# Two-layer cross-attention block on eight cores: the projections of sequence 1's queries and the split of its second context are moved in the hand-written order

## The chip, the cores and the metric

The kernel runs on all eight cores of one Trainium2 chip. Each core works on two of the sixteen sequences, with the same program and no traffic between cores. The metric is the device time of one execution in microseconds, that of the slowest core; the median of three runs is quoted.

## The reference

```python
def block(x, ctx):                      # x, ctx: (16, 256, 256)
    def mha(xq, xkv, Wq, Wk, Wv, Wo, causal):   # 16 heads of 16, all with biases
        scores = q @ k.T / sqrt(16)     # causal mask in the first layer
        return softmax(scores) @ v @ Wo
    n = layernorm(x)
    h = mha(n, n, ..., causal=True)     # layer A: self-attention
    x = x + mha(h, ctx, ..., causal=False)      # layer B: keys and values from the context
    n = layernorm(x)
    top, at = top_k(n @ W_gate + b_gate, 2)     # 8 experts, two with their scores as weights
    return x + sum_e w[e] * (relu(n @ W1[e] + b1[e]) @ W2[e] + b2[e])
```

All products are in float32. The kernel makes them of float32r matmuls with a high and a low part of each operand, so that a product is three matmuls (high by high, high by low, low by high).

## The kernel before

A core handles `B = 2` sequences of 256 positions in two attention layers, A and B, and then the experts. A pair of layer and sequence is a unit: 0 and 1 are layer A, 2 and 3 layer B.

**Order.** Nothing is scheduled at run time but by semaphores: every engine goes in its own order through the same list of ticks, from -19 to 102. `S_START` gives the tick of a unit half's first score pair (`scores`, line 973: two matmuls of one head into `s_bank`), one head a tick: heads 0 to 7 at ticks 0 to 7, 8 to 15 at 9 to 16, those of unit 1 (16 to 31) from 17 and 25. `T_START` does so for the shifted pairs (`shifted`, line 986, into `t_bank`): the same product again, transposed, with the row maximum subtracted by an extra row of the operand; 0 to 7 at ticks 13 to 20, 8 to 15 from 22, and so on. Behind a score pair VectorE takes the row maxima (`row_max`, lines 641 and 644). When the eight maxima of a unit half are there, TensorE transposes them (job `mt`, line 953), ScalarE copies the row out of PSUM and issues a small DMA that puts it into `stack_q` (`maxima`, line 507); the shifted pairs wait for that DMA. Behind a shifted pair ScalarE takes the exponent (`exponent`, line 500) and GpSimd masks it (line 472). `values` (line 1007) multiplies four heads at a time with the values.

**Jobs.** `JOBS_AT` puts the other products at ticks of TensorE: `xt` (transposed normalised input), `q1`, `k1`, `v1` (projections of layer A; of `q1` and `k1` the numbers 0 and 1 are the halves of sequence 0, 2 and 3 those of sequence 1), `k2`, `v2`, `q2` of layer B, `mt`, `hd`, `ot` (heads back into order), `wo`, `w1`, `w2`. Each job takes the next of three PSUM banks and waits until the job before it in that bank is evacuated. Evacuations stand on ScalarE (high part) and then VectorE (low part) at the job's tick, or a tick later for jobs in `LATE`; within a tick ScalarE does exponent, heads copy, evacuations, weight splits, context split, in that order.

**Weights.** Weights come in pairs by DMA (`LOADS_AT`, `load_weights` on SP) into four places, then ScalarE copies the high half (`weight_high`, line 489) and VectorE or GpSimd (those in `POOL_SPLITS`) subtracts to get the low half, at the ticks of `SPLITS_AT`. A load waits for the low halves of the pair that had its place. Weights 0 to 5 are those of attention, 6 to 21 those of the experts. Two places of attention weights are used again: `WO2` (weight 5) goes where `WQ1` was, and `weight_high` says so:

```python
for later, name, count in ((WK2, "k1", 2 * B), (WV2, "v1", B), (WO2, "q1", 2 * B)):
    if WEIGHTS[n] == ("att", later):
        act.wait_ge(done[name], count)
```

**Context.** `ctx_raw`, both contexts as loaded, lies in `prob` (the exponents' tile) until it is split into `act_t` by ScalarE and GpSimd, at `CTX_SPLIT`; `act_t[q]` holds the layer A input of the sequence before, so this waits until `q1`, `k1` and `v1` of it are done. `fold_raw` lies in `prob` too, for the job `fold`.

**Queries.** `q1` is evacuated into `staging_q`, and SP copies that in four DMAs a sequence to `stack_q` (`fill_queries`, line 362); both sequences of layer A share `staging_q`, so ScalarE waits for the DMAs of sequence 0 before it writes sequence 1. The keys go through `staging_k` in six DMAs (`fill_keys`, line 346). SP goes through the ticks as the engines do, one behind. `keep_warm` (line 800) are matmuls of zeros in `o_bank`, put at the ticks of `WARM_AFTER`.

## Time and profile before

| | us |
|---|---|
| median of three runs | 168.33 (166.92 to 168.53) |
| profiled execution, its own time | 167.84 |
| its span on the slowest core, core 4 | 166.1 |
| spans of the eight cores | 161.0 to 166.1 |

The span runs from the first to the last instruction of a core, and what the execution takes beyond it lies around it. All positions below are microseconds from the start of core 4's span. A group `L973 PE ... x2` is two matmuls of line 973; in square brackets stands how long the engine was idle ahead of it and what it was waiting for. PE is TensorE, DVE VectorE, ACT ScalarE, POOL GpSimd.

### The profile page before, as it was taken

What the parts mean: (1) busy time and instruction counts of PE and PEld (TensorE: products, weight loads), DVE (VectorE), ACT (ScalarE), POOL (GpSimd) and SP (SyncE); (2) the same over time, 40 slices, a digit from 0 to 9 for tenths busy, and PEclk for the clock granted to TensorE, in tenths of its full rate; (3) what the DMA queues carried; (4) which work ended last, traced back from release to release, by engine and by line L of the source; (5) the groups of instructions that cost most, each with busy time, mean ns of one, the idle gap of its engine ahead of it and who ended that gap; (6) DMA issues with size and microseconds to landing.
All of it is one profiled execution on the core that took longest, in us unless ns stands there. A gap on an engine that the chain in (4) does not pass through costs nothing.

```text
span 166.1 us, 3449 instructions; the slowest of 8 cores (161.0 to 166.1 us)
## 1 busy us (share of the span) xinstructions
PE 152.1 (92%) x1235; PEld 131.0 (79%) x1235; DVE 103.9 (63%) x323; ACT 92.7 (56%) x184; POOL 75.0 (45%) x89
## 2 busy tenths in 40 slices
PE   6999998488879999995999999999999999999991
PEld 5878887366658788854977677697999999999991
DVE  1368353999799937994569795412955855652443
ACT  3046161736867989542869675878443354635430
POOL 8748963795997965511300000114361514453410
PEclk9999999999999999998699999999999999999999
DMA  4998897587263636695271000000000000100001
GB/s 118 255 290 243 220 210 243 133 204 181 91 142 124 190 128 146 135 296 128 43 167 48 2 0 6 2 4 0 0 0 4 0 2 4 63 0 0 4 0 63
DMA packets 15708, 16.15 MB, mean 97 GB/s; under 512 B 1515, under 2 KB 14539, under 8 KB 15691
## 3 DMA queue, kind: packets, MB, share of 16 engines
q1 hardware_dynamic: 15611, 15.86, 36.1%
q8 instruction: 10, 0.16, 0.5%
q14 instruction: 7, 0.06, 0.1%
q10 hardware_dynamic: 80, 0.07, 0.1%
HBM read 7.98 MB, written 0.52 MB: 51 GB/s over the span
## 4 chain that ended last, share of the span: by engine, by line
PE 73%; DMA 10%; DVE 6%; SPq 4%; ACT 3%; issue 1%; ACTq 0%; POOL 0%; DVEq 0%; POOLq 0%
PE g_bank L810 21%; PE s_bank L810 11%; PE t_bank L986 8%; PE o_bank L1007 8%; PE s_bank L973 8%; PE o_bank L800 7%; DMA stack_q<-staging_q 4%; PE g_bank L818 4%; DMA raw_own<-in_w 3%; DMA stack_q<-mrow 3%; SPq L346 2%; PE g_bank L928 2%; SPq L362 2%; PE g_bank L934 1%; DVE s_bank L644 1%
## 5 line engine op out<-in xcount | busy, mean ns | idle before, releaser
L500 ACT ACTIVATE prob<-t_bank 128x384 f32<-128x384 f32 (+1 forms) x64 | 32.8, 543 | 10.7 <-PE t_bank L986 9.2
L973 PE MATMUL s_bank<-stack_k,stack_q 128*128 128x256 f32 x128 | 29.4, 314 | 5.5 <-DVE mx L644 4.5
L973 PEld LDWEIGHTS s_bank<-stack_k,stack_q 128*128 128x128 f32 x128 | 19.7, 193 | 11.8 <-issue 7.6
L986 PE MATMUL t_bank<-stack_q,stack_k 128*128 128x256 f32 x128 | 26.4, 296 | 2.5 <-DMA stack_q<-mrow 1.9
L986 PEld LDWEIGHTS t_bank<-stack_q,stack_k 128*128 128x128 f32 x128 | 19.6, 193 | 4.9 <-DMA stack_q<-mrow 2.3
L477 POOL TENSOR_TENSOR staging_q<-raw_own,staging_q 128x512 fp32r<-128x512 f32 x10 | 13.0, 1296 | 22.8 <-ACT staging_q L561 22.7
L637 DVE TENSOR_REDUCE mx<-s_bank 128x2 f32<-128x512 f32 x32 | 20.7, 685 | 2.3 <-PE s_bank L973 1.9
L810 PE MATMUL g_bank<-act_t,w_up 128*128 128x256 f32 x132 | 17.6, 283 | 0.0
L810 PEld LDWEIGHTS g_bank<-act_t,w_up 128*128 128x128 f32 x132 | 16.3, 188 | 0.7 <-issue 0.4
L406 POOL TENSOR_TENSOR rstd<-rstd,cst 128x2 f32<-128x2 f32 x4 | 3.1, 774 | 28.3 <-DVE rstd L619 27.3
L800 PE MATMUL o_bank<-staging_q 128*128 128x512 f32 x47 | 14.6, 454 | 1.4 <-POOL staging_q L410 1.4
L1007 PE MATMUL o_bank<-prob,val 128*32 128x256 f32 (+1 forms) x256 | 15.4, 358 | 0.0
L472 POOL TENSOR_SCALAR_AFFINE_SELECT prob<-prob 128x256 f32<-128x256 f32 x32 | 13.8, 448 | 3.7 <-ACT prob L500 3.3
L644 DVE CUSTOM_DVE_ANT_0 s_bank<-s_bank,cst 128x256 f32<-128x256 f32 x32 | 14.8, 463 | 0.0
L727 DVE SCALAR_TENSOR_TENSOR sums<-g_bank,wexp,sums 128x256 f32<-128x256 f32 x20 | 8.8, 479 | 8.0 <-PE g_bank L810 7.8
L800 PEld LDWEIGHTS o_bank<-staging_q 128*128 128x128 f32 x47 | 10.2, 224 | 3.5 <-POOL staging_q L410 1.4
L810 PE MATMUL g_bank<-w_down,staging_q 128*128 128x256 f32 x84 | 11.2, 282 | 0.0
L477 POOL TENSOR_TENSOR o_t<-x_in,o_t 128x512 fp32r<-128x512 f32 x5 | 6.4, 1287 | 10.2 <-ACT o_t L561 10.2
L1007 PEld LDWEIGHTS o_bank<-prob,val 128*32 128x32 f32 x256 | 6.7, 109 | 4.9
L641 DVE CUSTOM_DVE_ANT_0 s_bank<-s_bank,cst 128x128 f32<-128x128 f32 x32 | 9.7, 303 | 1.3 <-PE s_bank L973 1.0
L556 ACT ACTIVATE raw_own<-g_bank,bias 128x256 f32<-128x256 f32 x14 | 5.9, 471 | 8.3 <-PE g_bank L810 8.3
L818 PE MATMUL g_bank<-act_t,w_att 128*128 128x256 f32 x72 | 10.3, 287 | 0.1
(146 smaller groups left out, 290.7 us busy)
## 6 DMA issues: line engine op xcount, KB each, us to landing
stack_k<-w_down SPq DMA_DIRECT2D x24, 128.0 KB, 3.0
stack_q<-staging_q SPq DMA_DIRECT2D x8, 256.0 KB, 4.7
sums<-in_w SPq DMA_DIRECT2D x4, 512.0 KB, 5.3
raw_own<-in_w SPq DMA_DIRECT2D x4, 512.0 KB, 4.6
stack_q<-staging_q SPq DMA_DIRECT2D x16, 128.0 KB, 2.7
prob<-in_watt SPq DMA_DIRECT2D x3, 512.0 KB, 7.3
x_in<-in_x SPq DMA_DIRECT2D x2, 256.0 KB, 4.3
prob<-in_ctxT SPq DMA_DIRECT2D x1, 512.0 KB, 11.4
```

Of the source, the lines that this page charges most:

```text
L472: nc.gpsimd.affine_select(out=diagonal, in_=diagonal, compare_op=ALU.is_ge, fill=0.0, base=0, pattern=[[0, 2], [1, P]], channel_multiplier ...
L477: nc.gpsimd.tensor_tensor(hid[number % HIDDEN][:, LO], relu[number % HIDDEN][:], hid[number % HIDDEN][:, HI], ALU.subtract).then_inc(hid_l ...
L500: nc.scalar.activation(prob[:, h % HALF, low:], t_bank[n % 2][:, low:], ACT.Exp, scale=HD ** -0.5) \
L637: nc.vector.tensor_reduce(mx[q][:, :, col:col + 1], s[:, :].rearrange("p (c k) -> p c k", c=2), AX.X, ALU.max).then_inc(max_done, 1)
L641: nc.vector.tensor_tensor_reduce(out=s[:, 0:P], in0=s[:, 0:P], in1=cst[:, CAUSAL + P:CAUSAL + 2 * P], scale=1.0, scalar=-3e38, op0=ALU.add ...
L644: nc.vector.tensor_tensor_reduce(out=s[:, S:2 * S], in0=s[:, S:2 * S], in1=cst[:, CAUSAL:CAUSAL + 2 * P], scale=1.0, scalar=-3e38, op0=ALU ...
L800: nc.tensor.matmul(o_bank[:], zeros[:, 0:P], zeros, start=True, stop=True)
L810: last = nc.tensor.matmul(g[:, o * D:(o + 1) * D], still[:, a, c, o * P:(o + 1) * P], moving[:, b, c, :], start=(c == 0 and a == b), stop= ...
L818: last = nc.tensor.matmul(g[:, 0:S], weights[:, a, c, o * P:(o + 1) * P], data[:, b, c, :], start=(c == 0 and a == b), stop=(c == C2 - 1 a ...
L973: return nc.tensor.matmul(s_bank[g % 2][:, c * S:(c + 1) * S], stack_q[q][:, at(h), c * P:(c + 1) * P], stack_k[q][:, at(h), h % 2, :], st ...
L986: return nc.tensor.matmul(t_bank[n % 2][:, col:col + S], stack_k[u % B][:, at(h), h % 2, c * P:(c + 1) * P], stack_q[u % B][:, at(h), :], ...
L1007: last = nc.tensor.matmul(o_bank[32 * i:32 * i + 32, lo:base + S], val[q][:, c, h, :], src, start=(c == 0), stop=(c == 1), skip_group_chec ...
```

## The change

Five things are moved. The query halves of sequence 1 (`q1` numbers 2 and 3) go from ticks 1 and 2 to ticks 9 and 10, behind `mt` number 0, and `v1` number 1 from 3 to 4 and into `LATE`. The first keys of layer B (`k2` 0 and 1) go from ticks 10 and 11 to 11 and 12. The split of the second context goes from tick 5 to tick 11. The splits of weights 8 to 13 go to later ticks. And the raw contexts lie in rows 4 and 5 of `prob` rather than in 0 and 1, where the first pair of weights is loaded before them: so SP waits for the second weight's low half and loads them last, and the waits of the exponents follow the rows: the one that overwrites rows 0 waits for nothing more, the third for `foldb`, the fifth for both contexts.

```diff
 JOBS_AT = {
...
-    -2: [("xt", 1), ("foldb", 0), ("fold", 0), ("k1", 2)], -1: [("k1", 3)], 1: [("q1", 2)], 2: [("q1", 3)], 3: [("v1", 1)],
-    9: [("mt", 0)], 10: [("k2", 0)], 11: [("k2", 1)], 17: [("mt", 1)], 25: [("mt", 2)], 27: [("hd", 0)],
+    -2: [("xt", 1), ("foldb", 0), ("fold", 0), ("k1", 2)], -1: [("k1", 3)], 4: [("v1", 1)],
+    9: [("mt", 0), ("q1", 2)], 10: [("q1", 3)], 11: [("k2", 0)], 12: [("k2", 1)], 17: [("mt", 1)], 25: [("mt", 2)], 27: [("hd", 0)],
...
 SPLITS_AT = {
-    -6: [2], 0: [3], 8: [4, 5, 6], 12: [7], 15: [8], 18: [9], 20: [10], 21: [11], 27: [12], 29: [13], 32: [14],
+    -6: [2], 0: [3], 8: [4, 5, 6], 12: [7], 20: [8], 22: [9], 25: [10], 26: [11], 28: [12], 30: [13], 32: [14],
...
-CTX_SPLIT = (3, 5)
+CTX_SPLIT = (3, 11)
...
-        ctx_raw = prob[:, 0:B, :].rearrange("p q (c s) -> p q c s", c=C2)
+        ctx_raw = prob[:, 4:4 + B, :].rearrange("p q (c s) -> p q c s", c=C2)
...
             load_fold()
-            load_ctx()
             load_weights(2)
             load_gate()
+            weights_split(sp, EARLY_SPLITS - 1)
+            load_ctx()
...
-                elif n == 0:
+                elif n == 2:
+                    act.wait_ge(done["foldb"], 1)
+                elif n == 4:
                     act.wait_ge(ctx_split, B)
-                    act.wait_ge(done["foldb"], 1)
```

On TensorE, from tick 0 on, the two query halves (`act_t1` with `w_att`, six matmuls each) stand between the first score pairs (`s_bank` from `stack_k`), and the values of sequence 1 (`w_att` with `act_t1`) behind the fourth. Before:

```order
L973 MATMUL s_bank1<-stack_k0,stack_q0 128x256 x2
L818 MATMUL g_bank2<-act_t1,w_att 128x256 [waits xt_read,fold_read]
L818 MATMUL g_bank2<-act_t1,w_att 128x256 x5
L973 MATMUL s_bank0<-stack_k0,stack_q0 128x256 [waits max_done,filled_q10]
L973 MATMUL s_bank0<-stack_k0,stack_q0 128x256
L818 MATMUL g_bank0<-act_t1,w_att 128x256 [waits k1_read]
L818 MATMUL g_bank0<-act_t1,w_att 128x256 x5
L973 MATMUL s_bank1<-stack_k0,stack_q0 128x256 [waits max_done]
L973 MATMUL s_bank1<-stack_k0,stack_q0 128x256
L810 MATMUL g_bank1<-w_att,act_t1 128x256 [waits xt_read,k1_read]
L810 MATMUL g_bank1<-w_att,act_t1 128x256 x11
```

After the change, at tick 9, where `cst,mx0` is the transposes of the first maxima:

```order
L975 MATMUL s_bank0<-stack_k0,stack_q0 128x256 [waits max_done,filled_q00]
L975 MATMUL s_bank0<-stack_k0,stack_q0 128x256
L955 MATMUL g_bank0<-cst,mx0 8x128 [waits max_done,k1_read]
L955 MATMUL g_bank0<-cst,mx0 8x128
L820 MATMUL g_bank1<-act_t1,w_att 128x256 [waits xt_read,k1_read]
L820 MATMUL g_bank1<-act_t1,w_att 128x256 x5
L975 MATMUL s_bank1<-stack_k0,stack_q0 128x256 [waits max_done]
```

The query halves now stand behind the first maxima's transposes, one on either side of a score pair.

On ScalarE, from tick 1 to tick 12: `staging_q<-g_bank` are the high halves of `q1`, `act_t` those of the contexts, `w_att<-raw_own` those of weights 4 and 5, `mrow` the copy of the maxima's row with the DMA behind it, `w_down<-g_bank` those of `k2`. Before:

```order
L578 ACTIVATE staging_q<-g_bank2,bias 128x2x256 [waits filled_q20,filled_q10,filled_q30,filled_q00,q1_done]
L578 ACTIVATE staging_q<-g_bank0,bias 128x2x256 [waits q1_done]
L601 ACTIVATE act_t0<-prob 128x512 [waits q1_done,k1_done,v1_done,ctx_loaded]
L601 ACTIVATE act_t1<-prob 128x512 [waits q1_done,k1_done,v1_done,ctx_loaded]
L489 ACTIVATE w_att<-raw_own 128x512 [waits v1_done,w_in2]
L489 ACTIVATE w_att<-raw_own 128x512 [waits q1_done,w_in2]
L489 ACTIVATE w_up<-sums 128x512 [waits w_in3]
L541 ACTIVATE mrow<-g_bank2 8x256 [waits mt_done]
L507 DMA stack_q0<-mrow 2x4x256 [waits mt_read]
L578 ACTIVATE w_down<-g_bank0,bias 128x2x256 [waits filled_k,k2_done]
L578 ACTIVATE w_down<-g_bank1,bias 128x2x256 [waits k2_done]
```

And after:

```order
L603 ACTIVATE act_t0<-prob 128x512 [waits q1_done,k1_done,v1_done,ctx_loaded]
L490 ACTIVATE w_att<-raw_own 128x512 [waits v1_done,w_in2]
L490 ACTIVATE w_att<-raw_own 128x512 [waits q1_done,w_in2]
L490 ACTIVATE w_up<-sums 128x512 [waits w_in3]
L543 ACTIVATE mrow<-g_bank0 8x256 [waits mt_done]
L509 DMA stack_q0<-mrow 2x4x256 [waits mt_read]
L580 ACTIVATE staging_q<-g_bank1,bias 128x2x256 [waits filled_q20,filled_q10,filled_q30,filled_q00,q1_done]
L580 ACTIVATE staging_q<-g_bank2,bias 128x2x256 [waits q1_done]
L603 ACTIVATE act_t1<-prob 128x512 [waits q1_done,k1_done,v1_done,ctx_loaded]
L580 ACTIVATE w_down<-g_bank0,bias 128x2x256 [waits filled_k,k2_done]
L490 ACTIVATE w_down<-sums 128x512 [waits w_in3]
L502 ACTIVATE prob<-t_bank0 128x384 [waits st_done]
```

The high halves of `q1` are behind the copy of the maxima's row and its DMA, the split of the second context behind them; the first three weight splits have kept their place ahead of the copy.

## Rows read from the trace of the kernel before

**Rows 1.** The page: head, and busy time of each engine.

```profile
span 166.1 us, 3449 instructions; the slowest of 8 cores (161.0 to 166.1 us)
...
PE 152.1 (92%) x1235; PEld 131.0 (79%) x1235; DVE 103.9 (63%) x323; ACT 92.7 (56%) x184; POOL 75.0 (45%) x89
```

**Rows 2.** Timeline of TensorE: start, us, instructions, [idle before <- releaser].

```profile
25.19 0.87 PE L818 MATMUL g_bank<-act_t,w_att 128*128 128x256 f32 x6
...
30.32 0.51 PE L973 MATMUL s_bank<-stack_k,stack_q 128*128 128x256 f32 x2 [1.91 <-DVE mx L644]
...
32.06 0.48 PE L973 MATMUL s_bank<-stack_k,stack_q 128*128 128x256 f32 x2 [1.01 <-DVE mx L644]
...
34.09 0.38 PE L953 MATMUL g_bank<-cst,mx 128*8 128x128 f32 x2 [0.16 <-DVE mx L644]
...
37.90 0.50 PE L986 MATMUL t_bank<-stack_q,stack_k 128*128 128x256 f32 x2 [0.16 <-DMA stack_q<-mrow]
...
40.63 0.47 PE L973 MATMUL s_bank<-stack_k,stack_q 128*128 128x256 f32 x2
...
43.70 0.51 PE L986 MATMUL t_bank<-stack_q,stack_k 128*128 128x256 f32 x2 [0.48 <-ACT prob L500]
...
48.84 0.48 PE L973 MATMUL s_bank<-stack_k,stack_q 128*128 128x256 f32 x2 [0.82 <-DVE mx L644]
...
57.00 0.38 PE L953 MATMUL g_bank<-cst,mx 128*8 128x128 f32 x2
```

**Rows 3.** The chain of waits in order of time: start, us, what.

```profile
21.22 7.09 DMA stack_q<-staging_q
...
35.87 5.03 DMA raw_own<-in_w
...
72.98 4.55 DMA stack_q<-mrow
```

**Rows 4.** Timeline of ScalarE, 28 to 35 us.

```profile
28.41 1.27 ACT L578 ACTIVATE staging_q<-g_bank,bias 128x512 fp32r<-128x512 f32 x2 [3.62 <-DMA stack_q<-staging_q]
...
30.61 1.14 ACT L489 ACTIVATE w_att<-raw_own 128x512 fp32r<-128x512 f32 x2
...
34.91 1.09 ACTq L507 DMA_DIRECT2D stack_q<-mrow  x1
```

**Rows 5.** Timeline of VectorE, 30 to 53 us.

```profile
30.52 0.74 DVE L699 TENSOR_TENSOR val<-g_bank,rows 128x256 f32<-128x256 f32 x2
31.19 0.29 DVE L641 CUSTOM_DVE_ANT_0 s_bank<-s_bank,cst 128x128 f32<-128x128 f32 x1
...
31.77 0.14 DVE L644 DVE_READ_ACCUMULATOR2_ANT mx<- 128x1 f32 x1
...
32.57 0.30 DVE L641 CUSTOM_DVE_ANT_0 s_bank<-s_bank,cst 128x128 f32<-128x128 f32 x1
...
34.57 0.14 DVE L644 DVE_READ_ACCUMULATOR2_ANT mx<- 128x1 f32 x1
...
46.29 0.14 DVE L644 DVE_READ_ACCUMULATOR2_ANT mx<- 128x1 f32 x1
...
52.65 0.14 DVE L644 DVE_READ_ACCUMULATOR2_ANT mx<- 128x1 f32 x1
```

**Rows 6.** Timeline of GpSimd at 34 us.

```profile
34.01 1.29 POOL L465 TENSOR_TENSOR w_up<-sums,w_up 128x512 fp32r<-128x512 f32 x1
```

**Rows 7.** Timeline of SP at 30 us, and the page's DMA issues (median to landing).

```profile
30.68 4.38 SPq L362 DMA_DIRECT2D stack_q<-staging_q  x4
...
stack_q<-staging_q SPq DMA_DIRECT2D x8, 256.0 KB, 4.7
```

**Rows 8.** Windows of core 4: stretch, busy us of each engine, granted clock, DMA.

```profile
28.00:32.00 4.00, 1.14 (x6) 0.51 (x4) 2.86 (x13) 3.58 (x7) 1.72 (x2) 1.00 0.52 156
74.00:78.00 4.00, 1.82 (x9) 1.23 (x10) 2.83 (x6) 0.55 (x2) 1.27 (x1) 1.00 0.80 192
78.00:82.00 4.00, 4.00 (x23) 4.00 (x22) 1.94 (x4) 3.34 (x6) 1.27 (x1) 0.57 0.02 4
```

2 rows, old and new, of the table LATE are left out of this document.

## The prediction

> **What bounds the kernel now.** I read the profile's first page, then the timeline of TensorE with its waits, then the chain of waits, and last the timelines of each engine around the moved work. The slowest of the eight cores spans 166.1 us and TensorE is busy for 92% of it [rows 1], so a saving counts only where TensorE stands still. Its timeline shows the two longest waits of this half, both for VectorE's maxima: 1.91 us ahead of the score pair of head 5 and 1.01 us ahead of that of head 6 [rows 2]. The chain of waits shows why [rows 3]: the last query DMA of sequence 0 is issued at 21.22 and takes 7.09 us. ScalarE stands for 3.62 us until it has landed, since the bias of `q1` number 2 is written into the same staging tile [rows 4], and VectorE stands behind ScalarE with the maxima of heads 3 and 4. Three more waits stand later: 0.48 us ahead of 43.70 (for an exponent) and 0.82 us ahead of 48.84 (for a maximum behind a weight split of 1.75 us) [rows 2, 5].
>
> Four rules from the rows let me lay the new order out by hand. A maximum starts 0.51 us after its score pair starts (32.06 and 32.57) [rows 2, 5]. The bank is free for the next pair 0.87 us after a maximum starts (31.19 and 32.06). Maxima that queue follow each other in about 0.6 us (31.19, 31.77) [rows 5]. Six matmuls of a query or key half are done 0.87 us after their start and keep TensorE for about 0.7 [rows 2].
>
> **Part 1, the query halves leave ticks 1 and 2.** Up to the score pair of head 3, at about 25.9, nothing moves: it waits for a maximum anyway. Then VectorE has no `q1` low half in its way. Maximum 3 starts at 26.3 and not at 29.5, pair 4 goes at 26.45, the values of sequence 1 (twelve matmuls, now behind pair 4) keep TensorE until 28.1, pair 5 goes at 28.35, pair 6 at 28.8 (its queries landed at 21.22 + 7.09 = 28.31, so that DMA is hidden but only just), VectorE adds the values' bias (0.74 for the two [rows 5]) and does maxima 6 and 7 from 30.1 and 30.7. The transposes of the first maxima follow 0.92 us behind maximum 7, as now, at **31.65 against 34.09: 2.4 us earlier**. If maxima 3 to 7 were to run no better than at present the gain would be nothing; no row speaks for more than 2.9 (the two waits together), so the ends are 0 and 2.9.
>
> **Part 2, the wait that takes its place.** ScalarE's order has the splits of weights 4, 5 and 6 at tick 8, ahead of the copy of the first maxima's row at tick 9. Weight 5 (`WO2`) goes into the place of `WQ1` and so waits for all four `q1` jobs. Today they are long done when ScalarE comes there. In the changed order the fourth one stands at tick 10, behind the transposes that ScalarE is to copy. So ScalarE, free at 28.8, stands until that job is done: transposes 31.65, `q1` number 2 at 31.8, score pair 9 at 32.5, `q1` number 3 from 32.75, done at 33.6. Then come two splits (1.14 for two [rows 4]), the copy of some 0.4 (half of what now lies between transposes and DMA, 34.09 and 34.91), and the DMA of the maxima leaves at **35.1; now it leaves at 34.91** [rows 4]. Of this DMA the trace shows 2.99 us from issue to the first shifted pair (34.91 to 37.90), and 4.55 us at the worst [rows 3]. The first shifted pair then starts at 37.9 to 39.6; I take 38.0, since SP has no query DMA under way beside it. That is 37.90 of today: the 2.4 us are given back whole. Behind ScalarE's wait stand `k2` number 0 on TensorE (it uses the bank that the copy frees, so 35.2 instead of 34.54) and the high half of `q1` number 2.
>
> **Part 3, VectorE behind it.** The low half of `q1` number 2 stands at tick 10 between maxima 9 and 10. Its high half on ScalarE runs from 35.65 (copy, then 0.55 to issue the DMA) to 36.3, so maximum 10 starts at 36.75 although its scores lie ready since 34. Pair 12 then goes at 36.75 + 0.87 = 37.6, maximum 11 follows the second low half at 37.75, pair 13 at 38.6, pair 14 at 39.6. `k2` number 1 is now evacuated at tick 13 behind the first exponent, at 39.0 to 39.7, and its low half holds maximum 13 until 40.1: pair 15 at 41.0, **pair 16 at 41.6 against 40.63, 1.0 us later**. VectorE's split of weight 4 helps by 0.6: it took 1.27 us beside a GpSimd split of 1.29, and another one 0.69 where none ran beside it [rows 5, 6]; GpSimd now waits for ScalarE at that moment. Queries of sequence 1 are issued by SP from 37.8; by the median of 4.7 us from issue to landing [rows 7] the first would land at 42.5. Pair 16 would then be 0.9 later still; I take 41.5, since no key DMAs lie ahead of them in the new place, as they do now. The whole of parts 2 and 3 costs between 2.4 (as if only the DMA were late) and 5.0 (with the DMA at 4.55); I take 3.4.
>
> The page "SBUF — State Buffer" (Terms) of the Trainium skill says that VectorE and GpSimd share one pair of ports under an exclusive lock, and that the one that comes second is blocked for the other's whole instruction. The rows agree so far (0.69 alone, 1.27 and 1.75 beside GpSimd's). By that rule the split of part 5, placed beside GpSimd's split of weight 10, would cost up to 1.1 us more than alone, and the sum would be 169.2 and not 168.7.
>
> **Part 4, ticks 17 to 25.** Splits 8, 9, 10 and 11 leave ticks 15 to 21 for 20 to 26. The wait of 0.48 ahead of the eighth shifted pair goes (today ScalarE has a split and a wait for its weights' DMA in front of it [rows 2, 3]); that pair comes at 44.3. The second maxima's row is copied at 42.9 and its DMA leaves at 43.2, so the ninth shifted pair comes at 46.1. VectorE's split of 1.75 is gone from tick 22, and with it the 0.82 us ahead of pair 24: **pair 24 at 48.4 against 48.84**. So this part gives back 1.4 us (at most 0.48 + 1.75 = 2.2; at least 0, if the weights of split 8, issued by SP at 40.5 only, behind the queries, need more than their 5.03 us [rows 3] and ScalarE stands for them at 45.2).
>
> **Part 5, ticks 25 to 33.** What left comes back here. ScalarE gets splits 10 and 11 (1.14 us) between exponents 11 and 14. VectorE gets split 11 at tick 27, for 0.69 to 1.75 us, waiting for its high half. The weights of split 12 need the place of 8 and 9: GpSimd is done with 9 at 48.9, where SP issues that load at 45.6 today, so it lands at about 53.3 and ScalarE stands 0.5 us for it with exponent 15 behind. By the same rules: exponent 12 until 51.4, shifted pair 15 at 52.4, fourth value group at 54.7 (54.07 now), score pair 31 at 56.4, transposes of the fourth maxima at **57.85 against 57.00** [rows 2]. This part costs 1.3 us; the ends are 0 (all hidden: VectorE has small gaps there) and 2.9 (1.14 + 1.75, nothing hidden).
>
> **The new place of the second context.** `ctx_raw` in the places of the first weight pair makes SP wait for VectorE's second split (done at about 10), when SP is still issuing the small loads. The same bytes are asked for in another order while the engines of DMA are busy all along; the first context is not needed before 25. Nothing either way; the three exponents' waits at ticks 13, 15 and 17 are met earlier by at least 1 us.
>
> **The sum.** -2.4 + 3.4 - 1.4 + 1.3 = **+0.9 us**, which is what the two positions of the fourth transposes say (57.85 less 57.00). From there on the program is the same, and the core has 109.1 us to go. The profiled execution took 167.84 us (span 166.1 and 1.7 around it); it lies 0.5 under the median of 168.33, inside the three runs. So 167.84 + 0.9 = **168.7 us**. A change under 1% (1.68 us) is about what a measurement of this kernel cannot tell from none.
>
> **Rivals.** *Clock (slower).* Between 33.7 and 41.6 TensorE is left with two key halves and about eleven pairs, with holes of 1.4, 0.8 and 0.8 us and no filling matmul. In the trace the granted clock fell to 0.57 in 78:82, that is, to 1.2 GHz for most of it, after a stretch 74:78 in which TensorE was busy for 1.82 of 4.00 us; but it stayed at 1.00 through 28:32, with 1.14 busy [rows 8]. So it can fall or not. Where it fell, four microseconds at the lower level held some 2 us of work more. In the maxima's stretch VectorE sets the pace, which hides part of it: 0.5 to 2 us, taken 1.6. This gives 168.7 + 1.6 = 170.3; it decides if the holes of part 2 come as large as computed. TensorE: Matmul & The Clock Gate (HAM oscillation) of the Trainium skill says that waits for DMA between short bursts of matmuls send the engine back to the lower clock each time; by that rule the time would be this rival's.
>
> *Transfers (slower).* The load for split 8 is issued 4.6 us later than now (40.5, 35.87) but its split only 4.4 us later. SP's four query DMAs took 4.38 us to issue [rows 7]; if they do again, the load lands at 47.5, ScalarE stands 2 us, and load 6 shifts by as much: 170.2. It decides when the load lands behind 45.4.
>
> *The lead survives (faster).* If ScalarE is not held (the split of weight 5 finds `q1` done), the row leaves at 32.5, the first shifted pair comes 1.9 us earlier, parts 4 and 5 cancel: 167.84 - 1.9 = 165.9 to 166.6. The wait in the code speaks against it; for it speaks only that the other parts could be milder than I set them (0 in part 5 and the full part 4 give 167.4 already, and a query DMA that contends less gives the rest).
>
> *No difference of the slowest core.* Other cores stood shorter for the query DMA (the first to end took 161.0 [rows 1]). They lose more than core 4 does, but do not set the time. What sets core 4 behind them lies mainly in 72 to 82 (a DMA of 4.55 and the clock), and that can fall otherwise: 167.5 to 169.5, inside the forecast's own range.
>
> **How the numbers follow.** Forecast with its neighbours 0.50 (own range 167.2 to 169.9), clock 0.20, transfers 0.13, lead survives 0.17. Faster by over 1% is the last, 0.17; slower by over 1% the two slower ones, 0.33; within 1% 0.50. The range takes in the slower rivals and cuts half of the faster one: 166.2 to 171.0.
>
> **What would show it.** Right: the transposes of the first maxima near 31.7; ScalarE idle from about 28.8 to 33.6, released by TensorE's `q1`; the copy of the row near 34.7; pair 16 near 41.6, pair 24 near 48.4, fourth transposes near 57.9. Part 1 is wrong if the first transposes are not at least 2 us earlier; part 2 if ScalarE copies the row before 33.5; the clock rival holds if the granted clock falls between 34 and 44. The prediction fails as a whole if cores differ in the stretch 66 to 83 by more than the sum here.

## The result and the profile after

The changed kernel takes **174.07 us** (median of four runs, 173.92 to 174.33), the kernel before in the same runs 167.62 us (166.62 to 168.53). The ratio is **1.039, with a 95% interval of 1.031 to 1.046**: slower by some 6.5 us, where 168.7 was forecast and 171.0 was the upper end of the range. An execution in which the cores of one die showed a lower clock, or that lay over 1.5% above the fastest of its kernel, is left out of every time and ratio from here on.

The page of the changed kernel, of its slowest core, core 0 (it answers to [rows 1]), with the granted clock in 40 equal slices of 4.3 us:

```profile
span 172.3 us, 3450 instructions; the slowest of 8 cores (167.0 to 172.3 us)
...
PE 157.1 (91%) x1235; PEld 135.3 (78%) x1235; DVE 102.8 (60%) x323; ACT 92.8 (54%) x184; POOL 75.0 (43%) x89
...
PEclk9999999975587999999789999999999999999999
```

All cores are later, also the two whose clock was 1.000 throughout (core 2, 168.9, and core 5, 167.0; in the kernel before core 2 had 1.000 and took 161.1). TensorE's timeline on core 0 is the counterpart of [rows 2]; the lines are two further down than before (955 the maxima's transposes, 975 scores, 988 shifted pairs, 820 query and key halves):

```profile
32.15 0.38 PE L955 MATMUL g_bank<-cst,mx 128*8 128x128 f32 x2 [0.16 <-DVE mx L646]
32.28 0.95 PE L820 MATMUL g_bank<-act_t,w_att 128*128 128x256 f32 x6
...
35.72 0.97 PE L820 MATMUL g_bank<-act_t,w_att 128*128 128x256 f32 x6 [1.33 <-ACT mrow L543]
36.53 0.40 PE L975 MATMUL s_bank<-stack_k,stack_q 128*128 128x256 f32 x2
38.25 1.65 PE L820 MATMUL g_bank<-act_t,w_att 128*128 128x256 f32 x6 [1.31 <-DVE staging_q L736]
39.70 0.63 PE L975 MATMUL s_bank<-stack_k,stack_q 128*128 128x256 f32 x2
40.13 0.63 PE L988 MATMUL t_bank<-stack_q,stack_k 128*128 128x256 f32 x2
...
43.08 0.50 PE L975 MATMUL s_bank<-stack_k,stack_q 128*128 128x256 f32 x2 [1.02 <-DVE mx L646]
...
43.80 0.48 PE L975 MATMUL s_bank<-stack_k,stack_q 128*128 128x256 f32 x2
...
44.51 0.38 PE L955 MATMUL g_bank<-cst,mx 128*8 128x128 f32 x2
...
50.27 0.51 PE L988 MATMUL t_bank<-stack_q,stack_k 128*128 128x256 f32 x2 [1.87 <-DMA stack_q<-wexp_stack]
```

Four new waits stand in it (1.33, 1.31, 1.02, 1.87). The first shifted pair, at 40.13, shows none of its own: its row has landed, and it stands in the queue behind the second key half at 38.25, which waits for VectorE's low half of the queries to free its bank. ScalarE on core 0 shows where this comes from; these rows answer to [rows 4]:

```profile
28.96 0.63 ACT L490 ACTIVATE w_att<-raw_own 128x512 fp32r<-128x512 f32 x1 [3.15 <-PE g_bank L812]
34.26 0.63 ACT L490 ACTIVATE w_att<-raw_own 128x512 fp32r<-128x512 f32 x1 [4.66 <-PE g_bank L820]
...
35.31 0.36 ACT L543 ACTIVATE mrow<-g_bank 8x256 fp32r<-8x256 f32 x1
35.70 1.09 ACTq L509 DMA_DIRECT2D stack_q<-mrow  x1
36.99 1.27 ACT L580 ACTIVATE staging_q<-g_bank,bias 128x512 fp32r<-128x512 f32 x2 [1.32 <-issue]
...
40.79 0.49 ACT L502 ACTIVATE prob<-t_bank 128x384 f32<-128x384 f32 x1 [0.92 <-PE t_bank L988]
41.18 0.68 ACT L580 ACTIVATE w_down<-g_bank,bias 128x512 fp32r<-128x512 f32 x1
...
45.33 0.52 ACTq L509 DMA_DIRECT2D stack_q<-wexp_stack  x1
...
48.93 0.63 ACT L490 ACTIVATE w_up<-raw_own 128x512 fp32r<-128x512 f32 x1 [1.46 <-DMA raw_own<-in_w]
```

The split of weight 5 is held for 4.66 us by the query halves, and the row that TensorE made at 32.15 is copied at 35.31. The issue of its DMA occupies ScalarE for 1.09 us, and the query halves' evacuation starts 1.68 us behind the copy's start. At 41.18 a second thing: the high half of `k2` number 1, moved by a tick, now stands behind the first exponent. VectorE waits for it before its low half, and the next maximum stands behind that:

```profile
41.90 0.48 DVE L736 SCALAR_TENSOR_TENSOR w_down<-g_bank,bias,w_down 128x256 fp32r<-128x256 f32 x1 [0.79 <-ACT w_down L580]
```

At 48.93 a third: ScalarE stands 1.46 us for the weights of split 8. It does so on seven of the eight cores (0.24 to 2.54 us). On core 0 that wait is over before the ninth shifted pair gets its row at 50.27, and so it is hidden there.

SP's queue on the same core, against [rows 7]:

```profile
39.25 4.25 SPq L362 DMA_DIRECT2D stack_q<-staging_q  x4
43.60 0.56 SPq L316 DMA_DIRECT2D raw_own<-in_w  x1
...
45.07 0.38 SPq L316 DMA_DIRECT2D sums<-in_w  x1
```

The query DMAs leave 8.6 us later than the 30.68 of [rows 7], and two weight pairs of 512 KB each follow right behind (with a transfer of 8 KB between them). The second maxima's row, 8 KB, leaves ScalarE's queue at 45.33, just behind both. (On cores 1, 2, 5 and 7 it leaves between the two.) It is needed 2.91 us after its issue in the kernel before (on all eight cores, with no wait); here the ninth shifted pair gets it 4.94 us after. The trace has the landings too. On the four cores with both pairs ahead of the row (0, 3, 4, 6) the shifted pair starts 0.07 to 0.30 us before the second pair has landed, and on the other four 0.03 to 0.38 us behind the landing of the first. So on every core the row comes within 0.4 us of the weight pair issued last ahead of it. The clock and the DMA load by stretch (us, busy time and instructions of PE, PEld, DVE, ACT and POOL, then granted clock, DMA share, GB/s), to be read beside [rows 8]:

```profile
34.00:38.00 4.00, 1.61 (x12) 1.19 (x10) 0.53 (x3) 2.42 (x5) 2.87 (x4) 1.00 0.01 2
38.00:42.00 4.00, 3.75 (x18) 3.60 (x18) 3.01 (x16) 3.08 (x7) 3.87 (x6) 0.57 0.33 49
42.00:46.00 4.00, 2.94 (x20) 2.30 (x19) 3.90 (x22) 1.97 (x6) 1.87 (x5) 1.00 0.90 206
46.00:50.00 4.00, 2.40 (x24) 1.50 (x24) 2.70 (x16) 1.89 (x4) 1.55 (x4) 1.00 0.88 276
50.00:54.00 4.00, 3.73 (x29) 2.64 (x30) 1.37 (x8) 2.37 (x5) 3.42 (x6) 0.71 0.01 4
```

TensorE was busy for 1.61 of 4 us ahead of the first fall (0.57, that is 1.2 GHz for most of the stretch) and for 2.40 ahead of the second. The DMA engines do next to nothing in 34 to 38 and are nearly full in 42 to 50.

**A measure that repeats.** The position of the first maxima's transposes differs between the cores and the executions of one kernel by more than the change moves it (32.2 to 34.2 on the eight cores of the one before). The distances from one set of maxima's transposes to the next differ less: 7.17 to 7.57 for the first on the cores of the kernel before. In e11, whose order is the same in this stretch, a single core reaches 7.84, and the median is again 7.18. So I read each run by them: medians of the eight cores in the profiled execution, in us. A to D are the four transposes (`mt` 0 to 3); "row 2" is the time from the issue of the second maxima's row to the shifted pair that needs it, and that pair's wait. Where the wait is 0 the row may have landed sooner.

| kernel | A | A to B | B to C | C to D | D | row 2, median (wait) | time against before |
|---|---|---|---|---|---|---|---|
| before | 33.58 | 7.18 | 7.78 | 7.53 | 56.05 | 2.91 (0) | |
| changed | 32.41 | 12.13 | 8.42 | 9.45 | 62.67 | 4.57 (1.43) | 1.039 |
| e1 splits 5, 6 moved | 32.22 | 9.77 | 8.90 | 9.26 | 60.78 | 5.08 (1.85) | 1.033 |
| e2 keys back | 32.95 | 11.50 | 8.79 | 9.62 | 63.13 | 4.53 (1.41) | |
| e3 context's place | 33.33 | 7.19 | 7.81 | 7.52 | 56.02 | | 0.998 |
| e4 splits later | 34.20 | 7.26 | 6.82 | 9.04 | 58.06 | 2.91 (0) | 1.005 |
| e10 keys later | 34.20 | 8.41 | 7.70 | 7.52 | 57.59 | | 1.004 |
| e7 queries back | 32.70 | 8.95 | 7.20 | 9.05 | 57.56 | 3.10 (0) | 1.015 |
| e5 loads behind the row | 32.26 | 12.15 | 7.00 | 11.08 | 63.14 | 3.00 (0) | 1.054 |
| e6 e1 with zeros | 32.16 | 9.58 | 9.80 | 9.20 | 61.24 | 5.41 (2.05) | 1.046 |
| e9 three repairs | 32.12 | 9.36 | 7.44 | 9.68 | 58.72 | 3.55 (0.40) | 1.022 |
| e8 queries at 5, 6 | 32.54 | 10.52 | 7.21 | 9.04 | 58.97 | 3.13 (0) | 1.016 |
| e12 e8, rest as before | 33.05 | 9.37 | 9.22 | 7.53 | 59.05 | 2.99 (0) | 1.019 |

By it the change's loss up to D is 6.6 us. Its parts are -1.2 ahead of A, +4.95, +0.65 and +1.9 (6.3; medians do not quite add). Behind D nothing is added (107.00 us to the end before, 106.56 after). That last stretch is no fixed number: its medians lie between 106.6 and 108.6 in the kernels of the table, and the wait of the fifth maxima's row in it differs from core to core (0 to 1.71 us in the kernel before).

### The profile page after: what moved, and what is told of

Same layout as the page of the kernel before. It is cut to its first block, busy times and chain, and to the rows that moved or that the text cites. A ratio compares the mean times of both kernels' runs of the same rounds, so it can differ in the third digit from the quotient of the medians.

```text
span 172.3 us, 3450 instructions; the slowest of 8 cores (167.0 to 172.3 us)
## 1 busy us (share of the span) xinstructions
PE 157.1 (91%) x1235; PEld 135.3 (78%) x1235; DVE 102.8 (60%) x323; ACT 92.8 (54%) x184; POOL 75.0 (43%) x89
## 3 DMA queue, kind: packets, MB, share of 16 engines
HBM read 7.98 MB, written 0.52 MB: 49 GB/s over the span
## 4 chain that ended last, share of the span: by engine, by line
PE 76%; DVE 7%; ACT 6%; DMA 5%; issue 2%; ACTq 1%; POOL 0%; DVEq 0%; POOLq 0%
PE g_bank L812 22%; PE s_bank L812 10%; PE t_bank L988 9%; PE s_bank L975 8%; PE o_bank L1009 7%; PE o_bank L802 7%; PE g_bank L820 5%; DMA stack_q<-wexp_stack 3%; DMA stack_q<-mrow 2%; ACT prob L502 2%; DVE s_bank L646 1%; DVE w_down L736 1%; PE g_bank L930 1%; ACTq L509 1%; ACT w_down L580 1%
## 5 line engine op out<-in xcount | busy, mean ns | idle before, releaser
L975 PE MATMUL s_bank<-stack_k,stack_q 128*128 128x256 f32 x128 | 31.4, 333 | 3.4 <-DVE mx L646 2.6
L988 PE MATMUL t_bank<-stack_q,stack_k 128*128 128x256 f32 x128 | 28.8, 319 | 3.3 <-DMA stack_q<-wexp_stack 1.5
L975 PEld LDWEIGHTS s_bank<-stack_k,stack_q 128*128 128x128 f32 x128 | 22.1, 215 | 9.6 <-issue 6.3
L988 PEld LDWEIGHTS t_bank<-stack_q,stack_k 128*128 128x128 f32 x128 | 22.0, 215 | 6.0 <-ACT prob L502 2.3
L1009 PE MATMUL o_bank<-prob,val 128*32 128x256 f32 (+1 forms) x256 | 16.0, 370 | 0.0
L820 PE MATMUL g_bank<-act_t,w_att 128*128 128x256 f32 x72 | 11.3, 303 | 2.6 <-ACT mrow L543 1.3
L820 PEld LDWEIGHTS g_bank<-act_t,w_att 128*128 128x128 f32 x72 | 9.8, 200 | 3.6 <-ACT mrow L543 1.5
```

The source lines that it names most:

```text
L820: last = nc.tensor.matmul(g[:, 0:S], weights[:, a, c, o * P:(o + 1) * P], data[:, b, c, :], start=(c == 0 and a == b), stop=(c == C2 - 1 a ...
L975: return nc.tensor.matmul(s_bank[g % 2][:, c * S:(c + 1) * S], stack_q[q][:, at(h), c * P:(c + 1) * P], stack_k[q][:, at(h), h % 2, :], st ...
L988: return nc.tensor.matmul(t_bank[n % 2][:, col:col + S], stack_k[u % B][:, at(h), h % 2, c * P:(c + 1) * P], stack_q[u % B][:, at(h), :], ...
L1009: last = nc.tensor.matmul(o_bank[32 * i:32 * i + 32, lo:base + S], val[q][:, c, h, :], src, start=(c == 0), stop=(c == 1), skip_group_chec ...
```

## The experiments

**Splits 5 and 6 behind the query halves (e1).** The changed kernel with

```diff
-    ... 8: [4, 5, 6], 12: [7], ...
+    ... 8: [4], 11: [5, 6], 12: [7], ...
```

> The changed kernel with one edit: the splits of weights 5 and 6 go from tick 8 to tick 11, behind the last query half, so that ScalarE is not held ahead of the copy of the first maxima's row. Theory 1 (this wait is the cause of most of the 6.5 us): the row is copied at about 32.5 us instead of 35.3, the first shifted pair comes near 36.5 to 37.5, the granted clock does not fall before 45, and the time is 166.5 to 168.5 us, level with the kernel before. Rival (the query DMAs and weight loads, now late and together, are what costs): the second maxima's row still takes 4 us or more to land, and the time stays at 170 us or more.

173.15 us, ratio 1.033 (1.024 to 1.043). The hold is gone (on core 2 the row is copied at 32.60, behind transposes at 32.19), and A to B shrinks by 2.4 us, from 12.13 to 9.77. Yet the time falls by 0.9 only, and the intervals of the two ratios overlap, so even that is not certain. A part of the reason shows up to D, which comes 1.9 us earlier and not 2.4: the row of the second maxima is issued earlier, into the same two weight pairs, the shifted pair waits longer for it, and B to C grows by 0.5. TensorE, then ScalarE, on core 2:

```profile
48.55 0.80 PE L988 MATMUL t_bank<-stack_q,stack_k 128*128 128x256 f32 x2 [2.08 <-DMA stack_q<-wexp_stack]
```

```profile
42.85 0.52 ACTq L509 DMA_DIRECT2D stack_q<-wexp_stack  x1
```

That is 5.70 us for 8 KB. The other 1.0 us lies behind D (108.07 us to the end, 106.56 in the changed kernel), and no run shows why. The theory that the hold carries most of the loss (166.5 to 168.5 us) falls: it costs 2.4 where it stands, and 0.9 to 1.9 of that come back.

**The keys back at ticks 10 and 11 in the changed kernel (e2).**

```diff
-    ... 10: [("q1", 3)], 11: [("k2", 0)], 12: [("k2", 1)], ...
+    ... 10: [("q1", 3), ("k2", 0)], 11: [("k2", 1)], ...
```

> The changed kernel with the first keys of the second layer back at ticks 10 and 11. Theory 1: no matter, 173 to 175 us, since these keys wait for the bank that the maxima's copy frees. Rival (the low half of the second key half between the maxima, behind the first exponent, is a cause): 170 to 172 us.

173.23 and 174.69 us, as the changed kernel; two executions give no interval. A to B is 0.6 us shorter (11.50, against 12.13), which the time does not show.

**Two parts of the change alone, on the kernel before (e3, e4).** e3 has only the new place of the raw contexts, with SP's order and the exponents' waits; e4 only the later splits:

```diff
-    ... 15: [8], 18: [9], 20: [10], 21: [11], 27: [12], 29: [13], ...
+    ... 20: [8], 22: [9], 25: [10], 26: [11], 28: [12], 30: [13], ...
```

> The kernel before with only the place and the later load of the raw contexts (rows 4 and 5 of the exponents' tile, the load behind the second weight's split, the exponents' waits moved along). Both theories: 167 to 168.5 us, no difference. Rival (the late load disturbs the keys' and queries' DMAs): 169 us or more.

> The kernel before with only the splits of weights 8 to 13 at the later ticks. Theory 1: 166.5 to 168.5 us, what leaves ticks 15 to 21 comes back later. Rival (part 5 of the prediction, split 12 waits for a load that goes later, and VectorE's split between maxima, costs by itself): 169 us or more.

e3: 167.87 us, ratio 0.998 (0.994 to 1.003), nothing. e4: 167.91, ratio 1.005 (1.000 to 1.010). The table shows both halves of it: B to C is 1.0 shorter and C to D 1.5 longer, on every core. The splits leave one stretch that ScalarE bounds for another.

**The weight loads behind the row (e5).** The changed kernel; SP waits, ahead of the load for splits 8 and 9, until the second row has landed, and splits 8 to 13 stand at 24, 25, 27, 28, 30 and 31:

```diff
                 for j in LOADS_AT.get(tick, ()):
+                    if j == 4:
+                        sp.wait_ge(mrow_in[1], DMA_INC)
                     load_weights(j)
```

> The changed kernel with one wait more: SP issues the weights of splits 8 and 9 (and all behind them) only when the second maxima's row has landed, and splits 8 to 13 stand at ticks 24 to 31 instead of 20 to 30. Theory Q (queries issued late, so the second maxima's row shares the DMA engines with four query DMAs and two weight pairs): without the weights beside it the row's DMA takes 3 us or less instead of 4.9 on core 0, the eighth-plus-one shifted pair comes 1.5 to 2 us earlier relative to the second maxima's transposes, and if the splits do not stall the time is 171.5 to 173. Rival (the row is late because of the queries ahead of it alone): the row still takes over 4 us and the time is 174 to 176, since the loads come later. Clock rival: the fall between 38 and 42 us stays, and the time stays within 1 of 174.

176.10 us, ratio 1.054 (1.050 to 1.058). The local question is settled: the row is there in time on all eight cores, its pair follows 2.91 to 3.31 us after its issue, and B to C falls from 8.42 to 7.00, though the queries stay as late as in the changed kernel (SP issues them from 39.08 to 43.32 on core 0, the row leaves at 45.15). ScalarE, TensorE and SP on core 0:

```profile
45.15 0.52 ACTq L511 DMA_DIRECT2D stack_q<-wexp_stack  x1
```

```profile
48.06 0.40 PE L990 MATMUL t_bank<-stack_q,stack_k 128*128 128x256 f32 x2
```

```profile
39.08 4.24 SPq L362 DMA_DIRECT2D stack_q<-staging_q  x4
46.81 0.37 SPq L316 DMA_DIRECT2D raw_own<-in_w  x1
```

So the weight pairs make this row late; query DMAs that were all issued 1.8 us ahead of it do not. This run also takes split 8 and its wait for weights out of B to C. e9 below leaves them there (ScalarE waits 0.5 to 1.8 us), and its B to C is 7.44, so that wait is worth 0.4 at most.

The time did not follow, and my 171.5 to 173 is missed. On core 0 six weight splits (8 to 13) now stand on ScalarE between C and D, where the changed kernel has four; C to D takes 11.08, and D stands 0.5 later than without the repair. Behind D ScalarE waits for the next weights, which are also loaded later, 0.45 to 2.92 us on all eight cores (in the changed kernel on core 0 alone, 0.78). On core 0:

```profile
64.05 0.63 ACT L492 ACTIVATE w_up<-sums 128x512 fp32r<-128x512 f32 x1 [2.92 <-DMA sums<-in_w]
```

**The zeros (e6).** As e1, with matmuls of zeros at ticks 9 to 20:

```diff
-    ... 7: 1, 8: 1}
+    ... 7: 1, 8: 1, 9: 1, 10: 1, 11: 1, 12: 2, 13: 2, 14: 1, ... 20: 1}
```

> As the run with splits 5 and 6 behind the query halves, with matmuls of zeros at ticks 9 to 20 (one each, two at 12 and 13). Clock theory (the lower clock between 38 and 54 us costs 3 us or more of the 5.5): granted clock 1.00 up to 60 us on all cores and the time 169 to 171, against 173.2 without the zeros. Theory Q (queries late, the clock a small part): clock 1.00 but the ninth shifted pair still waits 2 us for its row, time 171.5 to 173. If the zeros themselves cost, the time is above 173.2.

174.49 us, ratio 1.046 (1.040 to 1.053). The granted clock is 1.00 in 38 to 46 on all eight cores, where in e1 it fell on six of them, as low as 0.63. A to B gains 0.2 by it. Then the shifted pair waits for its row, 2.05 us in the median, and on four of the eight cores (0, 2, 3 and 4) the clock falls in or behind that hole. On core 4:

```profile
42.00:46.00 4.00, 3.80 (x36) 2.96 (x35) 3.20 (x19) 2.09 (x6) 2.96 (x9) 1.00 0.91 260
46.00:50.00 4.00, 1.52 (x11) 1.31 (x11) 1.32 (x9) 1.35 (x4) 1.67 (x2) 1.00 0.24 74
50.00:54.00 4.00, 4.00 (x31) 3.09 (x31) 1.91 (x11) 2.19 (x6) 3.75 (x6) 0.57 0.26 69
```

So a clock kept up through ticks 9 to 20 brought nothing that shows while the row was late. The time even lies above e1's, as the third of the expectations has it for zeros that cost by themselves; as the intervals overlap, that is not shown, and it is not ruled out either. Nor does the run say that the clock costs nothing. In the changed kernel A to B takes 11.45 to 11.55 us on the three cores whose clock was 1.00 in 38 to 42, and 11.91 to 12.82 on the other five; B to C takes 9.78 to 10.26 on the three whose clock fell in 50 to 54 and 7.76 to 8.54 elsewhere. The three with the long B to C have a C to D of 9.03 to 9.16, the others one of 9.28 to 9.90. On core 0, the slowest, that is 12.36 less 11.5 and 9.78 less 8.2, less some 0.5 in C to D: about 2 us, an estimate from a comparison of cores and not from a run that changes the clock alone. On core 5, with none of it, D still stands at 60.41.

**Queries back (e7).** The changed kernel with only its query halves where they were:

```diff
-    ... 4: [("v1", 1)],
-    9: [("mt", 0), ("q1", 2)], 10: [("q1", 3)], 11: ...
+    ... 1: [("q1", 2)], 2: [("q1", 3)], 4: [("v1", 1)],
+    9: [("mt", 0)], 11: ...
```

> The changed kernel with q1 numbers 2 and 3 back at ticks 1 and 2, all else of the change kept (context place and ticks, v1 at 4, k2 at 11 and 12, splits later). Theory Q (moving the query halves is the cause, all else worth less than 1 us together): 167.5 to 169.5. Rival (the parts add up: later keys, the later second context and later splits together carry 2 us or more): 170 to 172.

169.54 us, ratio 1.015 (1.010 to 1.019), between the two expectations. Moving the queries costs 1.039 less 1.015, **about 4 us**; the rest of the change 2.5. In the rest the 1.8 us of A to B was unexpected. Core 5, TensorE:

```profile
37.37 0.50 PE L988 MATMUL t_bank<-stack_q,stack_k 128*128 128x256 f32 x2 [1.25 <-DMA stack_q<-mrow]
40.19 0.50 PE L975 MATMUL s_bank<-stack_k,stack_q 128*128 128x256 f32 x2 [1.24 <-DVE mx L646]
```

and VectorE there:

```profile
39.01 0.48 DVE L736 SCALAR_TENSOR_TENSOR w_down<-g_bank,bias,w_down 128x256 fp32r<-128x256 f32 x1 [1.85 <-ACT w_down L580]
```

VectorE stands 1.85 us for the high half of `k2` number 1, which ScalarE does only behind the first exponent, and a maximum stands behind VectorE. The first row is also waited for longer, 1.17 us in the median where the kernel before has 0.32.

**The keys alone (e10).** The kernel before with

```diff
-    ... 10: [("k2", 0)], 11: [("k2", 1)], ...
+    ... 11: [("k2", 0)], 12: [("k2", 1)], ...
```

> The kernel before with one part of the change, the keys of layer B (k2 0 and 1) at ticks 11 and 12. In the run with the queries back, the high half of k2 number 1 stood behind the first exponent on ScalarE and the 16th score pair waited 1.24 us for a maximum held up by it. If that is the price of the keys: first to second maxima's transposes 8.0 to 9.0 us instead of 7.2 and the time 168.5 to 170 (ratio 1.005 to 1.012). Rival (it is the second context's later split or the later values): no difference, 167 to 168.5.

A to B grows by 1.2 us, from 7.18 to 8.41, with the same wait of 1.24 on core 2. The time is 168.11, ratio 1.004 (1.000 to 1.008), under the 168.5 that I expected at least: half of the local loss shows, at the edge of what the runs can tell. Keys (0.6) and splits (0.8) make 1.4 of e7's 2.5, each with an interval that reaches to about nothing; the other 1.1 I did not take apart (values a tick later, second context at tick 11, or parts that do not add).

**Three repairs at once (e9).** The changed kernel with e1's splits, e2's keys, and only the second load behind the row:

```diff
+                    if j == 5:
+                        sp.wait_ge(mrow_in[1], DMA_INC)
```

> The changed kernel with three repairs at once: splits 5 and 6 behind the query halves (tick 11), the keys of layer B back at ticks 10 and 11, and the second of the two weight loads (splits 10 and 11) issued only when the second maxima's row has landed. If the loss of 6 us is the sum of hold, keys and the row's DMA behind weights: first to second maxima's transposes 8 to 9 us, wait of the ninth shifted pair under 1 us, time 169 to 171. Rival (the row of the second maxima is late behind the query DMAs alone, so nothing helps that keeps the queries behind the first transposes): the wait stays at 1.5 us or more and the time is 172 to 174.

170.56 us, ratio 1.022 (1.014 to 1.029): some 2.9 of the 6.5 us come back. Time and wait are as expected; A to B (9.36) is not quite, it was to be 8 to 9. Next to e1 it is only 0.4 shorter, which is what the earlier keys bring here. One weight pair beside the row and not two: 3.55 us from issue to use, wait 0.40. With e5 and the changed kernel that makes a series: no pair 3.0 us, one 3.55, two 4.6. The two are both ahead of the row or one on either side of it. The rest is A to B with 2.2 us and C to D with 2.15 more than before, against 1.5 gained ahead of A and 0.3 in B to C.

**The queries at ticks 5 and 6 (e8, e12).** e8 is the changed kernel with `q1` 2 and 3 at 5 and 6; e12 has the keys and the splits of before as well.

```diff
-    ... 4: [("v1", 1)],
-    9: [("mt", 0), ("q1", 2)], 10: [("q1", 3)], 11: ...
+    ... 4: [("v1", 1)], 5: [("q1", 2)], 6: [("q1", 3)],
+    9: [("mt", 0)], 11: ...
```

> The changed kernel with q1 numbers 2 and 3 at ticks 5 and 6, behind the landing of the first sequence's queries and ahead of the first maxima. Theory Q: ScalarE's wait for the staging tile is gone, its split of weight 5 no longer waits, the queries of sequence 1 are issued some 5 us earlier than in the changed kernel and land before the second maxima's row; first transposes at 31.5 to 33, time 165.5 to 168. Rival (the lower clock comes from the maxima's stretch running ahead of its DMAs in any order): clock falls again between 36 and 44 and the time is 169 to 172.

> As the run with q1 numbers 2 and 3 at ticks 5 and 6, but with the keys of layer B at ticks 10 and 11 and the splits of weights 8 to 13 at the ticks of before. If those two parts carry the 2.3 us that the run with the queries back lost: 167 to 168.5, the same as before (the first transposes come 1 to 2 us earlier, their row lands at the same time, behind the query DMAs). Rival (queries at 5 and 6 themselves cost, as they share the DMA engines with the first row): 169 to 171. Faster than 166.5 only if the row's DMA does not wait for the queries.

e8: 170.32 us, ratio 1.016 (1.011 to 1.021); e12: 170.49, ratio 1.019 (1.009 to 1.029). My first theory missed twice. Now it is the row of the *first* maxima that goes out among the query DMAs. e12, core 4, TensorE:

```profile
39.88 0.50 PE L988 MATMUL t_bank<-stack_q,stack_k 128*128 128x256 f32 x2 [1.73 <-DMA stack_q<-mrow]
```

SP's queue there, and a wait of ScalarE:

```profile
34.22 4.18 SPq L362 DMA_DIRECT2D stack_q<-staging_q  x4
38.51 0.98 SPq L316 DMA_DIRECT2D raw_own<-in_w  x1
```

```profile
35.14 1.13 ACTq L509 DMA_DIRECT2D stack_q<-mrow  x1
...
44.25 0.63 ACT L490 ACTIVATE w_up<-raw_own 128x512 fp32r<-128x512 f32 x1 [1.96 <-DMA raw_own<-in_w]
```

The clock rival of e8 also came true. On six of the eight cores the granted clock is 0.50 to 0.59 in 40 to 44; core 4:

```profile
40.00:44.00 4.00, 3.30 (x15) 3.15 (x16) 3.09 (x20) 1.57 (x4) 1.57 (x4) 0.50 0.54 178
```

A to B takes 9.94 to 11.15 us on these six and 9.59 to 9.62 on the other two. In e12 it takes 9.37 to 9.90 on the five whose clock fell between 36 and 44, and 8.22 to 8.34 on the other three. As most of the cores with the lower clock also had their row later, the two causes are not separated.

In e12 split 8, at its old tick, waits 1.96 us for a load that went out behind the later queries, and B to C is 9.22. Of these runs, the one with late queries and early splits (e12) pays in B to C, and the one with both late (e8) pays the 1.5 in C to D.

**Zeros in the later hole (e11).** The kernel before with nine matmuls of zeros at ticks 54 to 57, in the hole whose clock fall [rows 8] show.

```diff
-    ... 7: 1, 8: 1}
+    ... 7: 1, 8: 1, 54: 2, 55: 2, 56: 2, 57: 3}
```

> The kernel before with nine matmuls of zeros at ticks 54 to 57, ahead of the shifted pairs that wait for the fifth maxima's row (74 to 78 us on core 4, where the granted clock fell to 0.57 just behind). Clock theory: the fall between 78 and 82 us costs about 2 us of the slowest core and goes with the hole, so the time is 164.5 to 166.5 (ratio 0.98 to 0.99) and the clock reads 1.00 on nearly all cores. Rival (the hole is the cost, not the clock): within 0.5 of before, as the wait for the row stays.

168.09 us, ratio 1.002 (0.996 to 1.007). On core 3, which waited 1.51 us for the same row, the clock is kept:

```profile
76.00:80.00 4.00, 3.39 (x25) 3.13 (x26) 0.90 (x2) 2.63 (x6) 1.28 (x1) 1.00 0.03 8
```

The kernel before has 0.67 there on core 3. The time did not change: the slowest core, core 0 at 165.4, was one that had no wait there and had its first transposes at 36.61, with a clock of 0.72 in 28 to 36. So the run shows that this late fall does not set the time by itself; what the fall costs on a core that has it stays open. No version run here beats the kernel before.

## Why the prediction was wrong

Up to D the forecast was +0.9 and the medians give +6.3. The miss of 5.4 us has four terms: part 1 gave 1.2 less than its 2.4, parts 2 and 3 cost 1.55 more than their 3.4, part 4 cost 0.65 where it was to give back 1.4 (2.05), and part 5 cost 0.6 more than its 1.3. The step that failed in kind is part 4; parts 1 to 3 had the mechanism and the wrong sizes.

**Part 1** (first transposes at 31.65, 2.4 earlier) had the right sign and half the size. They stand at 32.15 on core 0, and by the medians the gain is 1.2. By the prediction's own sign (at least 2 us) this part was wrong. Over all runs the median position is 33.05 to 34.20 in the four kernels with the order of before up to there (before, e4, e10, e11), and 32.12 to 32.95 in the six with the queries behind it (changed, e1, e2, e5, e6, e9). The 2.4 were worked out on core 4, whose transposes stood at 34.09, among the latest; I had one execution of it, and on the eight cores of that one the position alone differs by 2.0.

**Part 2** (the wait that takes its place) was right in kind, and its row reads as forecast: idle 4.66 us until `q1` is done at 34.26, the copy 3.16 us behind the transposes (forecast 3.05). The terms behind it were too small. I took 0.55 us for the issue of the row's DMA although [rows 4] show 1.09; it took 1.09, and the query halves' high parts started 1.68 us behind the copy, where I had 0.95. And I let only the row's DMA decide the first shifted pair, at 38.0. It came at 40.13, not released by that DMA at all but queued behind the second key half, which waited 1.31 us for VectorE's low half of `q1` number 2, in whose bank it goes, and then ran at the lower clock in 1.65 us instead of 0.97. From transposes to first shifted pair it is 7.98 us here, against a forecast of 6.35 and 3.81 in [rows 2]. e1 prices the hold itself at 2.4.

**Part 3** (pair 16 at 41.6) came at 43.80 on core 0, 2.2 late, of which 0.5 stem from the transposes' later position. The mechanism named for `k2` number 1 was there: behind the first exponent, low half at 41.90, 1.02 us of wait for the maximum behind it. I had it end at 40.1. In the kernel before it costs 1.2 us of distance alone (e10); in the changed one, taking it back brings 0.6 (e2) or 0.4 (e9 against e1). Parts 2 and 3 together, +3.4 with an upper end of 5.0, are a mis-sized term: A to B grew by 4.95. Of that the hold is 2.4 (e1) and the keys 0.4 to 1.2. The last 1.3 to 2.1 no run separates; the lower clock is in it on five cores, and the low halves of the queries between the maxima.

**Part 4** (gives back 1.4) is the step whose sign failed: B to C grew by 0.65. The half that the splits carry is real, 1.0 us in e4. But I gave the second row the 2.9 us of today, having placed the query DMAs and the weight load late only for the question whether split 8 finds its weights. They are also what this row shares the DMA engines with: 4.94 us on core 0. The ninth shifted pair came at 50.27, not 46.1; 2.1 us of that were there when the row left (45.33, not 43.2), and 2.0 are the row's own. e5 shows the cause: without the weight pairs beside the row B to C is 7.00, 0.8 shorter than before.

**Part 5** (+1.3) was near: +1.5 in e4, on every core, and +1.9 in the changed kernel, inside its ends of 0 and 2.9. VectorE's split in it, beside a split of GpSimd, took 0.69 to 1.83 us on the eight cores, 0.98 on core 0; the prediction had 0.69 to 1.75. On core 1 it was GpSimd's that got longer, 1.77 us, where 1.28 is usual. **The context's place** (nothing) was right: e3.

**The rivals.** *Clock* happened: 0.57 in 38 to 42, on five of eight cores below 0.7, and a second fall that I did not foresee. Its page in the Trainium skill, TensorE: Matmul & The Clock Gate (HAM oscillation), has bursts between waits for DMA lose the clock again and again. The trace agrees in part: all eight cores waited for the second row (0.68 to 1.95 us), and on three of them the clock fell in 50 to 54 (0.71 on core 0, 0.57 and 0.81 on cores 3 and 4), while on the other five it stayed at 1.00. The first fall, behind a hole that ScalarE and VectorE made while the DMA engines ran at a share of 0.01, needed no DMA. My price of 1.6 us was near, some 2 on the slowest core. *Transfers* had the right queue, and by the prediction's own rows it was nearer than its 0.13: a load issued at 40.5 that takes 5.03 us lands at 45.5, already behind the 45.4 that this rival asks for. The wait that it names came too, 1.46 us on core 0 at split 8, but it was hidden: what TensorE waited for in that stretch was the row's 8 KB, which I did not watch. Both slower rivals happened, together with the forecast's own wait; I had let each stand alone, and the range ended at 171.0. Added up at my prices they would still give only 168.7 + 1.6 + 1.5 = 171.8, 2.3 short of the measured time; the rest is in the sizes above. *The lead survives* did not happen: ScalarE was held. *No difference of the slowest core* did not either, as all cores are later.

The Trainium skill, DMA: Bandwidth & Descriptors (Queues, rings and completion order), says that a DMA engine takes turns between queues, a packet at a time. By that I would have expected a small transfer from ScalarE's queue not to wait for all that SP has issued. The trace bears out little of it. With two weight pairs under way the row took 4.57 us to its use in the median, instead of 3.0, and where both were ahead of it in the changed kernel, it was 0.07 to 0.30 us sooner there than the second of them; in e6 the lead was 1.3 us at the most. No run here shows how the engines divided their turns.

## What to carry over

When a producer moves later, list every transfer that it triggers, and for each small transfer that a matmul waits for, write down what else is on the DMA engines at its new time. A wait taken away shows its worth only with the next one down the line: e1 freed 2.4 us, 1.9 were left at D, and 0.9 in the time. And where slower rivals have the same origin, here the later query halves, ask what the time is if they come together, and let the range reach there.

## What the runs showed of the hardware

- From the issue of an 8 KB transfer on ScalarE's queue to its use it was 2.91 to 3.31 us with no weight pair beside it (e5; nothing waited for it there, so these are upper bounds), 3.2 to 3.8 with one pair of 512 KB issued ahead (e9), and 3.9 to 5.0 with two, both ahead or one just behind (the changed kernel), up to 6.0 in e6. Issued in the middle of four query DMAs it took 4.7 (e12, core 4).
- The issue of this kind of DMA took ScalarE 0.95 to 0.99 us for the first maxima's row on cores 1, 3, 5 and 7 and 1.08 to 1.13 on cores 0, 2, 4 and 6, and 0.50 to 0.53 for all the others, in every run here. Why the first is dearer is open.
- TensorE's clock fell from 2.4 to 1.2 GHz behind 1.61 us of work in 4, on core 0, and stayed at 1.00 on core 5 behind 1.88 in the same stretch. Cores 2 and 4 were busy for 2.16 and 2.20 there, and only core 4's fell, to 0.60. With matmuls of zeros in the hole it stayed at 1.00 (38 to 46 us in e6, 76 to 84 in e11, all eight cores), and the time got no shorter in either.
- Splits of VectorE and GpSimd that ran beside each other took longer on one of the two. Alone they took 0.69 and 1.28 us. Beside each other they took 1.83 and 1.28 on core 2 of the changed kernel, and 0.69 and 1.77 on core 1.
